# A later start for GpSimd's weight scalings and another rule in the order table of an attention and MLP kernel

## The edit

GpSimd waits, before the first scaling of MLP weights, until all eight splits of maxima are made. The order table takes 220 ns more for the split of a unit in the second chunk. Where several kinds of work can start at the same time, pairs and weighings now come before ring uses, unless VectorE would run out of scores while they run and a ring buffer is free within 100 ns.

```diff
+SHORT_AHEAD = 100
...
         start, _, kind = min((max(pe, at), rank, kind) for rank, (at, kind) in enumerate((
-            (at_use, RING_USE), (at_pair, PAIR), (at_weigh, WEIGH), (at_project, PROJECT), (at_values, VALUES))))
-        if kind in HALF_NS and at_use - pe < LOOK_AHEAD and pe + HALF_NS[kind] + visible + handoff > dve:
+            (at_pair, PAIR), (at_weigh, WEIGH), (at_use, RING_USE), (at_project, PROJECT), (at_values, VALUES))))
+        lasts, ahead = HALF_NS.get(kind, 0), LOOK_AHEAD
+        if kind in (PAIR, WEIGH):
+            columns, ahead = BANK - STEPS[m // 2 if kind == PAIR else step][2], SHORT_AHEAD
+            lasts = 230 + columns * 1.66 if kind == WEIGH else 20 + columns * 0.84 + (120 if diagonal(m // 2) else 0)
+        if kind != RING_USE and at_use - pe < ahead and pe + lasts + visible + handoff > dve:
             start, kind = max(pe, at_use), RING_USE
...
                 if n == len(CHUNKS[UNITS[u][1]]) - 1:
-                    dve += 900
+                    dve += 900 + 220 * UNITS[u][1]
                     split_done[u] = dve + handoff
...
                 if p == 2:
                     pool.wait_ge(ld_mlp, 16 * MLP_LOADS)
+                if p == 4:
+                    pool.wait_ge(maxp_ready, NU)
                 if p >= 4:
                     ins = nc.gpsimd.tensor_scalar(high_of[:, i, :], whole_of[:, i, :], lnw[:, 1, i:i + 1], None, ALU.mult)
```

## The computation

```python
x = x + attn(layernorm(x))   # x 1 x 1024 x 256: 16 heads, FFT of q and kv, cumsum over positions, inverse FFT, W_o
x = x + ffn(layernorm(x))
...
def ffn(hidden_states, ...):                       # 16 heads of 16, causal
    attn = attention(rmsnorm(hidden_states, ln1_w), Wq, Wk, Wv, Wo)
    mod = 0.1 * tanh(attn @ A)                     # A 256 x 16
    h = rmsnorm(hidden_states, ln2_w)
    gate = silu(h @ W_in_base.T + mod * (h @ A) @ B)
    up = h @ W_up_base.T                           # 256 -> 1024
    return hidden_states + gate * up @ W_down.T
```

## Baseline

| what | value |
|---|---|
| time, median of 3 runs | 273.6 us (273.18 to 273.62) |
| the profiled execution, its time / its span | 273.64 us / 271.4 us |
| granted TensorE clock, mean | 0.999 |
| TensorE busy | 257.8 us (95%) |
| VectorE busy | 188.6 us (69%) |
| ScalarE busy | 142.5 us (53%) |
| GpSimd busy | 50.1 us (18%) |
| the chain that ended last | TensorE 75%, VectorE 12%, issue 5%, DMA 3%, ScalarE 3% |

### One profiled run, no edit

One profiled execution on the slowest core, in us unless ns is written; L12 is line 12 of the kernel. 1 busy time (PEld: TensorE's weight loads), 2 busy tenths in 40 slices (PEclk: granted clock), 3 DMA queues, 4 the chain that ended last, 5 costly groups with the idle time before them and its releaser, 6 DMA issues.

```text
span 271.4 us, 4742 instructions
## 1 busy us (share of the span) xinstructions
PE 257.8 (95%) x1610; PEld 151.1 (56%) x1610; DVE 188.6 (69%) x637; ACT 142.5 (53%) x253; POOL 50.1 (18%) x40
## 2 busy tenths in 40 slices
PE   3999979979999999999999998999999999999996
PEld 3766655634545444433433432324587777779995
DVE  3169998859998898999899999914485554435111
ACT  2343565665466764666666658696725554334000
POOL 0932431311625400000020079100000000000000
PEclk9999999999999999999999999999999999999999
DMA  6940003699684381090210000000000000000111
GB/s 204 351 163 2 1 0 117 199 345 300 194 268 118 106 224 51 5 284 16 86 75 2 3 0 2 2 2 0 1 2 0 1 2 0 0 0 22 39 48 51
DMA packets 16096, 22.32 MB, mean 82 GB/s; under 512 B 1656, under 2 KB 13400, under 8 KB 16072
## 3 DMA queue, kind: packets, MB, share of 16 engines
q1 hardware_dynamic: 15928, 21.95, 25.8%
q10 hardware_dynamic: 144, 0.07, 0.2%
HBM read 14.37 MB, written 7.34 MB: 80 GB/s over the span
## 4 chain that ended last, share of the span: by engine, by line
PE 75%; DVE 12%; issue 5%; DMA 3%; ACT 3%; POOL 1%; SPq 0%; DVEq 0%; ACTq 0%; POOLq 0%
PE pair L886 14%; PE pv L796 11%; PE bank L750 11%; PE pair L765 10%; PE bank L932 8%; PE pair L640 3%; DVE junk L1306 3%; PE pv L886 3%; PE pair L771 2%; PE pair L702 2%; DMA k_stack<-spread 2%; PE bank L811 2%; ACT region_a L1085 1%; PE bank L593 1%; PE pv L702 1%
## 5 line engine op out<-in xcount | busy, mean ns | idle before, releaser
L1306 DVE CUSTOM_DVE_ANT_0 junk<-bank,cst 128x512 bf16<-128x512 f32 (+1 forms) x192 | 95.1, 554 | 9.3 <-PE bank L750 9.0
L1085 ACT ACTIVATE region_a<-pair 128x1024 f32<-128x1024 f32 (+3 forms) x96 | 73.4, 810 | 31.3 <-PE pair L771 22.4
L750 PE MATMUL bank<-k_stack,q_stack 96*128 96x512 bf16 (+1 forms) x192 | 50.1, 330 | 1.8 <-DMA k_stack<-spread 1.4
L765 PE MATMUL pair<-q_stack,k_stack 99*128 99x512 bf16 (+3 forms) x192 | 48.9, 327 | 0.7 <-ACT region_a L1085 0.6
L796 PE MATMUL pv<-region_a,vals 128*32 128x512 f32 (+3 forms) x384 | 40.9, 498 | 0.1
L750 PEld LDWEIGHTS bank<-k_stack,q_stack 96*128 96x128 bf16 x192 | 16.6, 96 | 39.4 <-DVE mpart L1306 27.3
L765 PEld LDWEIGHTS pair<-q_stack,k_stack 99*128 99x128 bf16 x192 | 17.9, 98 | 17.0 <-ACT region_a L1085 7.4
L771 PE MATMUL pair<-later_b,ident_b 128*128 128x128 bf16 x128 | 24.9, 219 | 0.0
L932 PE MATMUL bank<-w_down_hi,hidden 128*128 128x256 f32 x128 | 23.0, 282 | 0.0
L1122 ACT ACTIVATE vals<-pair 128x512 f32<-128x512 f32 x16 | 9.6, 598 | 22.3 <-PE pair L896 22.3
L932 PEld LDWEIGHTS bank<-w_down_hi,hidden 128*128 128x128 f32 x128 | 19.9, 189 | 0.0
(11 more groups left out here) (154 smaller groups left out, 406.8 us busy)
## 6 DMA issues: line engine op xcount, KB each, us to landing
spread<-region_c SPq DMA_DIRECT2D x8, 384.0 KB, 4.8
q_stack<-spread SPq DMA_DIRECT2D x8, 384.0 KB, 4.0
k_stack<-spread SPq DMA_DIRECT2D x8, 384.0 KB, 4.8
spread<-region_c SPq DMA_DIRECT2D x8, 256.0 KB, 4.3
region_b<-in_x SPq DMA_DIRECT2D x2, 512.0 KB, 8.3
spread<-region_c SPq DMA_DIRECT2D x8, 128.0 KB, 3.9
region_c<-in_wdown_t SPq DMA_DIRECT2D x2, 512.0 KB, 6.9
region_c<-in_wup_t SPq DMA_DIRECT2D x2, 512.0 KB, 7.5
```

Source lines behind the costliest of these rows:

```text
L750: nc.tensor.matmul(bank[use % RING][:, 0:keys], q_stack[0:KROWS, c, g, j, i % QT * P:(i % QT + 1) * P], k_stack[0:KROWS, g, k, j, 0:keys], ...
L765: last = nc.tensor.matmul(pair[m % 2][:, e, 0:BANK - q0], k_stack[0:KROWS + MROWS, g, b // QT, j, b % QT * P:(b % QT + 1) * P], q_stack[0: ...
L1085: nc.scalar.activation(probs[:, m % PRING, :, 0:columns], pair[m % 2][:, :, 0:columns], ACT.Exp, scale=HD ** -0.5).then_inc(exp_ready, 1)
L1306: nc.vector.tensor_tensor_reduce(junk[:, use % RING, 0:keys], bank[use % RING][:, 0:keys], cst[:, mask:mask + keys], 1.0, LOWEST, ALU.add, ...
```

## Measured

Run time went down by 0.75%.

The changed kernel took 272.0 us (median of 6 runs, 271.25 to 272.73), against 273.76 us (273.18 to 274.64) for the kernel before in the same session: a ratio of 0.9925, with a 95% interval of 0.9898 to 0.9953. It is about 0.7% faster. The profiled execution spans 269.8 us (271.75 us as timed), against 271.4 us before.

What follows compares the result with a forecast made beforehand. TensorE, in fixed order, was taken to bound the attention stage. From 273.6 us, 0.9 for GpSimd's wait and 0.7 for the order table were subtracted, giving 272.0 us, between 270.2 and 273.7.

Steps and rivals of the forecast that it cites:

- Waiting for the split removes 0.88 us there: Last split of maxima on VectorE: its small cast, on the chain, falls from 1.05 to 0.17 us once GpSimd's scalings wait.
- the table's 0.7 us: TensorE's order: transposes of maxima placed later, pairs and value products first, turn some waiting into work; 0.7 us gained.
- Some 12 of 120 us: Chain from 70 to 190 us: 7.8% issue and about 10% VectorE maxima and splits, waiting that could partly become work.
- the later scalings would fit: GpSimd's scalings end near 180.5 us, VectorE's last low half near 182, before its work at 184.36; some 2 us spare.
- The way to the other side: VectorE starves at late-filled ring buffers, last maxima come 2 us later, last pairs wait: 274.8 us; slower by over 0.2%: 0.16.

## Looking back

### Why the prediction was right, and which of its steps was not

The main cause of the measured 0.7% is the order table: it gives the whole gain by itself, and GpSimd's wait adds nothing to it. The numbers are those of the attention stage, from ScalarE's first reading of maxima rows to TensorE's first up product, 127.41 us before. With the new table and without the wait the stage was 1.88 us shorter (whole time 272.47 us, ratio 0.9931, interval 0.9904 to 0.9958); with both it was 1.86 us shorter (ratio 0.9925). The wait is not without effect: with the old table it made the stage 0.86 us shorter. But what it removes there, the table removes too.

- The total was right, 272.0 us foretold and measured, and that it hit so exactly is luck: the gain was forecast at 1.6 us and measured at 1.76 us, and the kernel before took 0.16 us more in that session than the 273.6 us from which the sum starts.
- The step that failed is "Waiting for the split removes 0.88 us there", taken as a gain of its own beside the table's 0.7 us. The two do not add: alone they measure 0.86 and 1.88 us, together 1.86 us. Taken in the order of the sum, the wait measures 0.86 us and the table on top of it 1.00 us; taken the other way round, the table measures 1.88 us and the wait nothing.
- The mechanism of that step was real in the old order. GpSimd's scaling held VectorE's cast in the last split of maxima for 1.05 instead of 0.17 us, and TensorE stood 0.94 us before it could transpose those maxima. With the wait alone that stop was gone. The new table removes the same stop by placing work ahead of the transposes: the trace has 74 pairs and 35 value products before them, against 73 and 34 before. Without the wait the split was ready at 169.58 us and TensorE came to it at 170.16 us. The scalings also hit the split less there, by 0.26 us; with the full 0.88 us it would have been ready at about 170.20 us (an estimate, 0.62 us added), so the stop would still have all but vanished. Two remedies for one stop are worth it once.
- Two more kernels fit. With the wait and pairs first the stage was 0.26 us shorter than with pairs first alone, where a stop of 0.38 us remained and the split's first operation had lost 0.26 us (0.43 against 0.17 us). With the wait and the 220 ns it was as long as with the 220 ns alone (126.49 us), because there the split came too late to be held at all.
- The table was undersized at 0.7 us, a figure for which the prediction had no row. Counting 220 ns more for the split alone made the stage 0.92 us shorter, pairs first alone 1.12 us, both 1.88 us. Half of the 1.88 us is the stop of 0.94 us. Of the rest, 0.48 us is there by the reading of maxima rows near 150 us, where both tables have done equally many pieces (82.71 us after the first reading of rows with the new table, 83.19 us before); the remaining 0.46 us comes after it. TensorE's loads for scores stood for a ring buffer 48 instead of 59 times in the changed kernel, which fits, but no run isolated these stops one by one, and this half stays open. The whole times do not rank the parts: they fell by 1.4 us with the wait alone, 1.35 us with the 220 ns alone and 1.5 us with pairs first alone, with intervals of about half a microsecond and more to either side.
- "Some 12 of 120 us" as the waiting that could become work was no measure of the gain. In the changed kernel the chain's shares of issue and of the maxima are larger (11.4 and 9.0%, from 7.8 and 6.6%), in a shorter stage. The chain alternates between two engines that are both nearly full (from 72 to 159 us of the kernel before TensorE is 98% busy and VectorE 92%); that a small shift decides through which of them it runs is the likely reason, and not shown.
- That the later scalings would fit was right, with less to spare than the 2 us foretold: they ended at 180.65 us and the last low half at 181.97 us, 0.47 us before VectorE's next work, which had itself moved from 184.36 to 182.43 us. With the wait and the 220 ns they did not fit: VectorE's next work came 1.15 us later after the first reading of rows than with the 220 ns alone, and the stage was no longer for it.
- The way to the other side, VectorE starving until the last unit's pairs wait, did not come: the last maxima ended at 167.66 us, before the change at 167.76 us.

### What to carry to other kernels

When two parts of a change remove the same stop, price the stop once: look at which of them leaves the waiting engine with work at that moment. An order table that counts a step on another engine too short can make the engine in fixed order stand there: TensorE stood 0.18, 0.26, 0 and 0.94 us before the transposes of the last four units, and with 220 ns more in the model it stood before none of them. The later place cost nothing here, as TensorE had independent work to do first. Measure a change of this size between two events of one trace around the stage, since whole times scatter by more than a microsecond.

### What the runs showed of the hardware

GpSimd's scaling of 128 x 1024 float32, 2.84 us long, holds some VectorE operations, and by the recorded spans in two stretches, not throughout. The fourth scaling starts 2.82 us after the third: at 167.91 us in the kernel before, 167.60 us with the new table alone and 167.37 us with pairs first alone. The first held VectorE operation ends at 169.05, 168.74 and 168.50 us, each time 1.13 or 1.14 us after that start. The next five or six small operations take 0.17 to 0.20 us each while the scaling runs on. Then another one is held, to 0.02 or 0.03 us after the scaling's end at 170.76, 170.45 and 170.21 us: a small `tensor_scalar` that takes 0.17 us with the 220 ns alone, after the scalings. In the kernel before it is this row (columns as above):

```profile
170.03 0.76 DVE L1379 TENSOR_SCALAR scale<-scale 128x8 f32<-128x8 f32 x1
```

The maxima of 512 columns, which read one operand from PSUM and one from SBUF, keep their 0.69 us throughout.

In all eight kernels a shorter GpSimd operation holds VectorE to its very end: the cast in the split of the second unit takes 0.53 us instead of 0.17 us and ends 0.03 us after GpSimd's subtraction of 128 x 512, which takes about 1.15 us. In the kernel before these are

```profile
73.75 1.15 POOL L1171 TENSOR_TENSOR region_c<-region_b,region_c 128x512 bf16<-128x512 f32 x1 [1.80 <-ACT region_c L996]
```

```profile
74.40 0.53 DVE L1341 CAST mparts<-mpart 128x16 bf16<-128x16 f32 x1
```

The Trainium skill, SBUF — State Buffer, section "SBUF: two separate sides", says that VectorE and GpSimd share one pair of ports, and that of a GpSimd operation and a VectorE operation that needs the pair (one with two inputs in SBUF while GpSimd reads SBUF, or one in a mode with two ports) the one that starts first has it for its whole instruction. That one holds the other agrees with these traces. For the scaling the whole instruction does not: among the small operations that ran in its middle at their usual 0.17 us are two subtractions with both inputs in SBUF. The profile's spans of GpSimd are rough, and why the hold comes in two stretches is open.

Larger operations are slowed as well: VectorE's low half of a weight took 1.28 us in the kernel before, after the scalings, and 2.13 to 2.14 us in the three cases of the changed kernel in which it ran beside a scaling.

From the start of the last addition to the end of the span, the four kernels with GpSimd's wait took about 2.9 us, and the four without it about 2.6 us. This costs no time: the measured time exceeds the span by 1.8 to 2.0 us with the wait and by 2.2 to 2.3 us without it, so that from the last addition to the end of the measured time the two groups are alike (4.8 to 4.9 us).
